# Node tables and final projection: bias rows added by VectorE while it empties PSUM, instead of by bias matmuls

## What was changed

The bias rows are loaded as fp32, repeated over all 128 partitions, and no longer split and packed. In the tables the 512-column matmul becomes two of 256 columns with a PSUM bank pair each: first the columns that get a bias (`vo_ps`), then the others (`pq_ps`). VectorE adds the bias while it empties `vo_ps`, for both blocks of a pair ahead of the pair's splitting; ScalarE empties `pq_ps`. In the final projection VectorE adds the bias while it empties PSUM, and takes relu and skip in a second operation, with the mix of a later block between the two.

```diff
 # layer_tables
-        out_ps = [K.ps(f"out_ps{i}", [P, 4 * D]) for i in range(2)]
+        pq_ps = [K.ps(f"pq_ps{i}", [P, 2, D]) for i in range(2)]
+        vo_ps = [K.ps(f"vo_ps{i}", [P, 2, D]) for i in range(2)]
...
-            sp.dma_start(bias_f[:, 0, :], row(bv[layer, :]).partition_broadcast(SPLITS)).then_inc(first_in, 16)
+            sp.dma_start(bias[:, 0, :], over_partitions(row(bv[layer, :]))).then_inc(first_in, 16)
...
                 sp.wait_ge(emptied, 2 * p + 2)
+                sp.wait_ge(biased, 2 * p + 2)
...
             def project(i):
                 pe.wait_ge(copied, i + 1)
                 if i >= 2:
+                    pe.wait_ge(biased, i - 1)
+                pe.matmul(vo_ps[i % 2][:, :, :], xt[:, i % 2, :], w[:, 1:3, :], start=True, stop=True
+                          ).then_inc(half_projected, 1)
+                if i >= 2:
                     pe.wait_ge(emptied, i - 1)
-                pe.matmul(out_ps[i % 2][:, :], xt[:, i % 2, :], w[:, :, :].rearrange("p f d -> p (f d)"),
-                          start=True, stop=False, skip_group_check=True)
-                pe.matmul(out_ps[i % 2][:, D:3 * D], ones[:, :], bias[:, :], start=False, stop=True,
-                          skip_group_check=True).then_inc(projected, 1)
+                pe.matmul(pq_ps[i % 2][:, :, :], xt[:, i % 2, :], w[:, 0:4:3, :], start=True, stop=True
+                          ).then_inc(projected, 1)
...
-            pe.wait_ge(biased, 1)
-            pe.wait_ge(cleared, 3)
+            pe.wait_ge(cleared, 2)
...
-                act.activation(out[:, i % slots, :, :], out_ps[i % 2][:, :].rearrange("p (f d) -> p f d", d=D),
-                               ACT.Copy).then_inc(emptied, 1)
+                act.activation(out[:, i % slots, 0:4:3, :], pq_ps[i % 2][:, :, :], ACT.Copy).then_inc(emptied, 1)
...
+            def add_bias(i):
+                dve.wait_ge(half_projected, i + 1)
+                p = i // 2
+                if i % 2 == 0 and p >= 2:
+                    dve.wait_ge(stored[p % 2], 32 * (p // 2))
+                dve.tensor_tensor(out[:, i % slots, 1:3, :], vo_ps[i % 2][:, :, :], bias[:, :, :], ALU.add
+                                  ).then_inc(biased, 1)
+
             def split_pair(p, between):
...
+                add_bias(2 * p)
+                add_bias(2 * p + 1)
                 dve.wait_ge(emptied, 2 * p + 2)
...
-            split3(dve, flat_rest, flat, *(bias_part[:, s, :] for s in range(3)), done)
...
 # finish
-            sp.dma_start(bias_f[:, :], row(b1).partition_broadcast(SPLITS)).then_inc(bias_in, 16)
+            sp.dma_start(bias[:, :], over_partitions(row(b1))).then_inc(bias_in, 16)
...
-                    pe.wait_ge(finished, i - 3)
-                pe.matmul(out_ps[i % 4][:, :], xt[:, i % 2, :], w[:, :], start=True, stop=False, skip_group_check=True)
-                pe.matmul(out_ps[i % 4][:, :], ones[:, :], bias[:, :], start=False, stop=True, skip_group_check=True
-                          ).then_inc(projected, 1)
+                    pe.wait_ge(biased, i - 3)
+                pe.matmul(out_ps[i % 4][:, :], xt[:, i % 2, :], w[:, :], start=True, stop=True).then_inc(projected, 1)
...
+            def add_bias(i):
...
+                dve.wait_ge(projected, i + 1)
+                dve.tensor_tensor(result[:, r % 2, i % chunk, :], out_ps[i % 4][:, :], bias[:, :], ALU.add
+                                  ).then_inc(biased, 1)
+
+            def close(i):
...
+                dve.wait_ge(biased, i + 1)
+                a = result[:, r % 2, i % chunk, :]
+                dve.scalar_tensor_tensor(out=a, in0=a, scalar=0.0, in1=skip[:, r % 4, i % chunk, :],
+                                         op0=ALU.max, op1=ALU.add).then_inc(finished, 1)
+
+            for i in range(BLOCKS):
+                add_bias(i)
+                if i + lead < BLOCKS:
+                    mix(i + lead)
+                close(i)
```

More of the change, by code:

```diff
@@ L530, in layer_tables @@
         w = K.sb("w", [P, 4, D])
[L531 to L535, removed]
+        bias = K.sb("bias", [P, 2, D])
         inv = K.sb("inv", [P, BLOCKS])
@@ L540, in layer_tables @@
         rest = K.sb("rest", [P, 2, D])
+        xt_ps = [K.ps(f"xt_ps{i}", [P, P]) for i in range(2)]
         t_ps = K.ps("t_ps", [P, 2, P])
         r_ps = K.ps("r_ps", [P, 2, D])
-        xt_ps = [K.ps(f"xt_ps{i}", [P, P]) for i in range(2)]
-        out_ps = [K.ps(f"out_ps{i}", [P, 4 * D]) for i in range(2)]
+        pq_ps = [K.ps(f"pq_ps{i}", [P, 2, D]) for i in range(2)]
+        vo_ps = [K.ps(f"vo_ps{i}", [P, 2, D]) for i in range(2)]
         cleared = K.sem("cleared")
@@ L562, in layer_tables @@
         projected = K.sem("projected")
+        half_projected = K.sem("half_projected")
         emptied = K.sem("emptied")
@@ L579, in _ @@
             sp.dma_start(w[:, 3, :], a1w[layer, 2 * D:3 * D, :]).then_inc(weight_in, 16)
-            sp.dma_start(bias_f[:, 0, :], row(bv[layer, :]).partition_broadcast(SPLITS)).then_inc(first_in, 16)
-            sp.dma_start(bias_f[:, 1, :], row(b0[layer, :]).partition_broadcast(SPLITS)).then_inc(first_in, 16)
+            sp.dma_start(bias[:, 0, :], over_partitions(row(bv[layer, :]))).then_inc(first_in, 16)
+            sp.dma_start(bias[:, 1, :], over_partitions(row(b0[layer, :]))).then_inc(first_in, 16)
             if follows:
@@ L616, in _ @@
             pool.memset(C.rel_tabs[:, 4, :, :], 0.0).then_inc(cleared, 1)
-            pool.memset(ones[:, :], 1.0).then_inc(cleared, 1)
             if not follows:
@@ L755, in _ @@
                               ALU.mult).then_inc(folded, 1)
-            flat = bias_f[:, :, :].rearrange("p f d -> p (f d)")
-            flat_rest = bias_rest[:, :, :].rearrange("p f d -> p (f d)")
-            split3(dve, flat_rest, flat, *(bias_part[:, s, :] for s in range(3)), done)
[L759 to L763, removed]
             if follows:
@@ L1494, in finish @@
         w = K.sb("w", [P, D])
[L1495 to L1499, removed]
+        bias = K.sb("bias", [P, D])
         inv = K.sb("inv", [P, BLOCKS])
@@ L1510, in finish @@
         skip_in = [K.sem(f"skip_in{i}") for i in range(4)]
-        cleared = K.sem("cleared")
         link = K.sem("link")
@@ L1551, in _ @@
             sp.wait_ge(stored[1], 16 * (chunks // 2 + 1))
-        @block.gpsimd
-        def _(pool):
-            pool.memset(ones[:, :], 1.0).then_inc(cleared, 1)
         @block.tensor
@@ L1563, in turn @@
                 pe.transpose(xt_ps[i % 2][:, :], acc[:, i, 0:D], C.ident[:, :]).then_inc(turned, 1)
-            pe.wait_ge(cleared, 1)
-            pe.wait_ge(biased, 1)
             pe.wait_ge(weight_in, 16)
@@ L1606, in _ @@
             dve.wait_ge(bias_in, 16)
[L1607 to L1612, removed]
             lead = 4
@@ L1615, in _ @@
                 mix(i)
-            for i in range(BLOCKS):
-                if i + lead < BLOCKS:
-                    mix(i + lead)
+            def add_bias(i):
+                r = i // chunk
+                if i % chunk == 0 and r >= 2:
+                    dve.wait_ge(stored[r % 2], 16 * (r // 2))
+                dve.wait_ge(projected, i + 1)
+                dve.tensor_tensor(result[:, r % 2, i % chunk, :], out_ps[i % 4][:, :], bias[:, :], ALU.add
+                                  ).then_inc(biased, 1)
+            def close(i):
                 r = i // chunk
```

## The computation

```
h = relu(layernorm(x));  y = h                                # 12500 nodes x 128
for l in range(2):                                            # attention layer, 200000 edges
    e = leaky_relu(concat(y[src], rel[type], y[dst]) @ A1[l] + A1b[l]) @ A2[l] + A2b[l]
    alpha = segment_softmax(e, dst);  gate = sigmoid(conf * G[l] + Gb[l])
    msg = (alpha * gate)[:, None] * (y[src] @ Wv[l] + bv[l]) * rel[type]
    y = relu(segment_sum(msg, dst) + y @ W0[l] + b0[l])
x = x + y
h = relu(layernorm(x))
x = x + relu((h + mean of h[src] over dst) @ W1 + b1)         # the final projection
```

## Baseline

| what | value |
| --- | --- |
| time, median of three runs | 7535.59 us |
| profiled execution: its time, its span | 7540.89 us, 7538.9 us |
| first layer's tables, first wide matmul | at 160.5 us |
| second layer's tables, last wide matmul | at 2898.2 us |
| final projection, first to last bias matmul (98) | 7431.7 to 7533.2 us |
| bias matmuls of the tables, 3x256 bf16 (196) | median 278 ns |
| first layer, preparing the bias rows on VectorE | 156.78 us to TensorE's first transpose at 159.69 us |
| TensorE waits for the prepared bias rows (2) | 38.0 us in all |
| final projection, 7430 to 7540 us | VectorE busy 53.72 us, granted clock 0.50, DMA share 0.64 |
| final projection, mix / relu and skip on VectorE | 0.34 / 0.29 us each |
| second layer, granted clock 2740 to 2800 us, then to 2900 us | 0.69, 0.89, 0.83, then 1.00 |

### Profiler output for the unedited kernel

One profiled execution on the slowest core, in us unless ns is written; L12 is line 12 of the kernel. 1 busy time (PEld: TensorE's weight loads), 2 busy tenths in 40 slices (PEclk: granted clock), 3 DMA queues, 4 the chain that ended last, 5 costly groups with the idle time before them and its releaser, 6 DMA issues. The chain is left out here.

```text
span 7538.9 us, 198225 instructions
## 1 busy us (share of the span) xinstructions
PE 5941.7 (79%) x47029; PEld 4990.7 (66%) x47029; DVE 5061.7 (67%) x15796; ACT 3776.1 (50%) x19493; POOL 5324.8 (71%) x5045
## 2 busy tenths in 40 slices
PE   2899999999999979999999999999144444444447
PEld 1488888888888845888888888888133333333345
DVE  5588888888888866888888888888633333333334
ACT  3577777777777755777777777777400000000001
POOL 1377777777777724777777777777277777777772
PEclk9999999999999989999999999999555555555555
DMA  5444444455444435444444445544522222222224
GB/s 153 142 139 140 140 140 141 140 141 139 139 141 140 140 113 155 140 139 140 139 142 140 141 140 140 141 141 140 155 53 53 53 53 53 52 52 53 52 52 121
DMA packets 613102, 890.62 MB, mean 118 GB/s; under 512 B 193758, under 2 KB 371989, under 8 KB 612997
## 3 DMA queue, kind: packets, MB, share of 16 engines
q0 software_dynamic: 210800, 542.36, 25.6%
q1 hardware_dynamic: 389459, 340.70, 16.3%
q10 hardware_dynamic: 12738, 6.40, 0.3%
HBM read 819.03 MB, written 69.77 MB: 118 GB/s over the span
## 5 line engine op out<-in xcount | busy, mean ns | idle before, releaser
L944 POOL DMA_INDIRECT a_got<-source_tab,a_index x3328 | 3750.9, 1127 | 1017.5 <-issue 961.0
L981 PE MATMUL a_z_ps<-rel_tabs,a_hot 128*128 128x256 bf16 x16640 | 2374.7, 274 | 47.1 <-issue 21.9
L1458 PE MATMUL s_sum_ps<-s_got,s_sel 128*128 x3328 | 924.6, 452 | 1174.5 <-issue 489.3
L1415 POOL DMA_INDIRECT s_got<-h_tab,s_index x1563 | 1495.3, 957 | 480.2 <-issue 422.4
L1458 PEld LDWEIGHTS s_sum_ps<-s_got,s_sel 128*128 128x128 f32 x3328 | 762.1, 325 | 1336.8 <-issue 1329.5
L981 PEld LDWEIGHTS a_z_ps<-rel_tabs,a_hot 128*128 128x128 bf16 x16640 | 1461.2, 98 | 242.3 <-issue 75.3
L1484 DVE TENSOR_TENSOR acc<-acc,s_sum_ps 128x129 f32 x1664 | 482.1, 290 | 1217.7 <-PE s_sum_ps L1458 1087.3
L990 PE MATMUL a_z_ps<-a_got,ident 128*128 128x128 f32 x6656 | 1069.8, 291 | 153.2 <-DMA a_got<-source_tab,a_index 144.8
L1084 DVE TENSOR_SCALAR a_hot<-a_row_sb,iota_part 128x512 bf16<-128x512 bf16 x3336 | 1158.3, 348 | 14.6 <-DMA a_row_sb<-row_tab 14.6
L1031 ACT ACTIVATE a_msg<-a_msg,a_wgt 128x128 f32<-128x128 f32 x3328 | 1064.8, 404 | 155.5 <-DVE a_wgt L1154 155.5
L1116 DVE SCALAR_TENSOR_TENSOR acc<-acc,a_shrink,a_sum_ps 128x129 f32 x3328 | 1109.2, 333 | 9.4 <-DVE acc L1116 2.6
(11 more groups left out here) (223 smaller groups left out, 5316.5 us busy)
## 6 DMA issues: line engine op xcount, KB each, us to landing
a_row_sb<-row_tab SPq DMA_DIRECT2D x834, 256.0 KB
a_got<-source_tab,a_index POOLq DMA_INDIRECT x3328, 3.3
source_tab<-t_out SPq DMA_DIRECT2D x98, 256.0 KB, 2.1
s_got<-h_tab,s_index POOLq DMA_INDIRECT x1563, 2.5
own_tab<-t_out SPq DMA_DIRECT2D x98, 128.0 KB, 2.1
a_col<-cols_tab SPq DMA_DIRECT2D x208, 32.0 KB
t_own<-own_tab SPq DMA_DIRECT2D x14, 448.0 KB, 3.9
u_own<-own_tab SPq DMA_DIRECT2D x14, 448.0 KB, 4.3
```

Of the source, the lines that this page charges most:

```text
L944: pool.indirect_dma_start(got[:, g, j, :, :].rearrange("p f d -> p (f d)"), None, C.source_tab, bass.IndirectOffsetOnAxis(ap=index[:, par, ...
L981: pe.matmul(z_ps[g % 2][:, j, :], hot[:, g % 2, pack, j, :], C.rel_tabs[:, n, :, :].rearrange("p f d -> p (f d)"), start=(n == 0 and j % 2 ...
L1415: pool.indirect_dma_start(got[:, t % RING, 0:D], None, C.h_tab, bass.IndirectOffsetOnAxis(ap=index[:, t:t + 1], axis=0)).then_inc(got_in[t ...
L1458: mm = pe.matmul(sum_ps[j // 2][:, j % 2, 0:AW], sel[:, g % 2, j, :], rows[:, bass.ds(place[j], AW)], start=True, stop=True)
```

## Forecast, written ahead of the run

TensorE was taken to set the pace where the change acts, with VectorE taking over in the second layer. Savings of 8 + 2 + 4.5 + 17, about 32 us, gave 7504 us, range 7488 to 7524.

## Timing with the edit

Run time stayed within half a per cent, down by 0.19%.

The median of 16 runs is 7521.61 us (7515.47 to 7527.60) after the change and 7534.48 us (7531.45 to 7545.45) before it, ratio 0.9981, 95% interval 0.9973 to 0.9989: 13 us faster.

The account below looks back on a forecast made before the run.

Parts of the forecast that it names:

- The second layer's tables: Second layer: VectorE's added adds make a pair about 2.6 us against TensorE's 2.66, VectorE takes over; about 2 us saved.
- The final projection: Final projection: VectorE's three operations fit about 0.83 us a block, most of 98 x 0.21 = 20 us comes; 17 taken.
- The first layer's tables: First layer: TensorE keeps the pace, a block takes 1.25 us instead of 1.33; 98 x 0.08 = 8 us saved.
- The preparation of the bias rows: Each layer's start: 2.8 us of preparation with TensorE waiting goes, less slower broadcast loads; 2 x 2.3, about 4.5 us saved.
- The way to slower: Second layer: TensorE, waiting on VectorE's adds, loses its clock; blocks near 2.1 us cost some 75 us, near 7580; slower 0.05.

## Review

### Why the prediction had the direction right and the size wrong

The change made the kernel 13 us faster (ratio 0.9981, 0.9973 to 0.9989), where about 32 us were forecast. The main cause of the outcome is two large effects that nearly cancel: the final projection gained 34.3 us in the profiled executions, and the second layer's tables lost 32.3 us; the first layer's tables gained 12.4 us. The two attention stages, which the change does not touch, were 7.4 us shorter in that execution. That is scatter: over the profiled executions of the six kernels, none of which changes them, their sum lies between 6944.6 and 6955.5 us. The medians, 13 us apart, are the better measure of the whole.

**The second layer's tables: a gain of 2 us was forecast, 32.3 us were lost.** The forecast put VectorE's work at 2.6 us per pair of blocks and let VectorE take over from TensorE's 2.66 us. That size held: 2.51 us per pair where nothing else interferes. The step that failed is that VectorE was taken to work without stops. The trace before already showed it waiting 39.8 us for its loads of own blocks (the rows of seven blocks, which VectorE combines with the sums of the first layer); the store loop issues these loads only as they are needed. Before the change ScalarE emptied all of TensorE's banks, TensorE shows no wait for that in this stage, and VectorE caught up between two loads. After it VectorE has two more operations per pair, and they empty half of each block's columns, behind the waiting combine in VectorE's order: each wait (4.13 us in one chunk of seven blocks) became part of the stage, and TensorE waited 54.6 us for VectorE's adds. With the loads issued one chunk earlier the changed kernel took 7475.6 us, 46 us less, and the stage 151.0 us instead of 197.0; the same edit in the kernel before was worth 3.7 us of 7535.7, inside the uncertainty (ratio 0.9985 to 1.0005). So VectorE's added work by itself did not cost the time; the late loads did, once VectorE had to empty banks as well. Whether it was the lost slack or the place of the adds behind the waiting combine that made them count, these runs do not separate.

**The final projection: 17 us were forecast, 34.3 us came.** That a block gets shorter by its bias matmul was right; the price of the bias matmul was too low, and so was the speed given to VectorE, whose three operations were put at 0.83 us a block and take 0.66. The bias matmul was read as the 0.21 us from its start to the next start. But without it a block of the tables takes TensorE 0.98 us instead of 1.33, and a block of the final projection at the lower clock at most 0.73 us instead of 1.05: 0.35 us and at least 0.32 us are gone. Once the clock has risen, VectorE, not TensorE, sets the pace of the final projection, 0.66 us a block. The rest of the price lay in the neighbours, which the start-to-start time gives to them: the weights of the bias matmul have three rows, and in the trace before they begin to load only when the matmul itself starts, and so do the weights of the transpose behind it. With the bias matmuls kept but their operands filled up to 128 rows (the bias with zeros), the kernel took 7469.9 us, 66 us less than before; a block of the tables took 1.07 us instead of 1.33, one of the final projection at the lower clock 0.75 instead of 1.05, and the final projection 69.4 us instead of 108.8. The final projection changed alone brought 36.6 us (ratio 0.9933 to 0.9966). The transfers, which I feared would close in, did not: the DMA share rose from 0.64 to 0.96, and VectorE waited only 2.6 us for stores.

The Trainium skill, "TensorE: Matmul & The Clock Gate", section "Step-by-step: what each phase is for", says that TensorE takes weight loads ahead of running matmuls when the row groups do not conflict or when the load goes to the background weight buffer. These traces agree where all weights have 128 rows (they loaded 0.10, 0.22 and 0.42 us ahead of their matmul in the places read). For the three-row weights, and for the transpose's 128-row weights right behind them, the trace of the kernel before shows that it does not happen. The same page of the Trainium skill, section "LDWEIGHTS (loading the stationary operand)", says that the load's time depends on columns and not on rows. The loads themselves agree, 90 ns for three rows and 98 ns for 128; what they hold up differs, as the 1.33 and 1.07 us show.

**The first layer's tables: 8 us and part of the preparation were forecast, 12.4 us came.** A 256-column pass was priced at 0.27 us by a line through a transpose's 0.17 us and a wide pass's 0.48 us; both points held time that belonged to the three-row weights (0.10 and 0.43 us with those weights over 128 rows). The 256-column pass measures 0.22 us. TensorE could have done a block in 0.98 us and not 1.25, and VectorE, which the forecast put below TensorE in this layer, became the limit here too, at some 2.4 us for a pair where TensorE took 2.66 before. That the gain came near the 8 us is thus in part luck.

**The preparation of the bias rows: 4.5 us were forecast, almost nothing came.** In the first layer TensorE's first transpose starts at 159.73 us after and at 159.69 us before, because the rows landed later: VectorE's first operation, which waits for them, starts at 158.73 us and not at 155.91. The last of them, now for 128 partitions, took 2.98 us from issue to that start instead of 1.38; it was also issued 1.22 us later (155.75 instead of 154.53), since the issue of a weight load ahead of it took 1.86 us instead of 0.43, for a reason that stays open. In the second layer the way from VectorE's first operation to the first transpose shrinks from 12.8 to 12.2 us.

**The way to slower** was a clock lost in the second layer, with TensorE's blocks near 2.1 us. It was in part there, 1.88 us a block on average and 0.85 granted on average between 2730 and 2914 us, against 0.94 before, but as a consequence: with the loads issued earlier, and VectorE's adds unchanged, it was 0.95.

### What to carry to other kernels

Before work moves to an engine that is not the limit, look at what that engine waits for: waits that cost little today can be paid in full once its slack is gone or TensorE waits for it, and an earlier load may be worth more than the change itself (46 us here, against 13). Price a matmul that is to go by the whole block with and without it, or by a neighbouring stream that lacks it, not from its start to the next start. A matmul with few rows of weights is worth trying with its operands filled up to 128 rows before it is replaced: that alone brought 66 us here, the replacement with earlier loads 60.

### What the runs showed of the hardware

A bias matmul over three rows made a block of the tables 0.26 us dearer for TensorE than the same matmul over 128 rows (1.33 against 1.07 us from one to the next), at the same width and type, where TensorE waited for nothing else. Between 128-row matmuls TensorE switched from fp32 to bf16 and back with no such gap: the transpose started 0.11 us after the bf16 matmul.

In the kernel before, TensorE's clock stayed at 0.50 through the whole final projection, with its matmuls following one another without a wait (busy 53.00 of the 53 us from 7480 us on). With the same matmuls over 128 rows it had reached 1.00 by 7404 us, after a first transpose at 7399.0; without bias matmuls by 7450 us, after a first transpose at 7442.6. It fell again for some stretches in both (0.85 from 7440 to 7463 us in the one, 0.84 from 7480 to 7490 us in the other). What lets it rise was not tried.
